# Query words, query projection and values reordered at the start of a top-k attention stage

**Trace summary.** One profiled execution on the slowest core, in us unless ns is written; L12 is line 12 of the kernel. 1 busy time (PEld: TensorE's weight loads), 2 busy tenths in 40 slices (PEclk: granted clock), 3 DMA queues, 4 the chain that ended last, 5 costly groups with the idle time before them and its releaser, 6 DMA issues. The chain is left out here.

```text
span 954.3 us, 16734 instructions
## 1 busy us (share of the span) xinstructions
PE 838.4 (88%) x5486; PEld 590.4 (62%) x5486; DVE 791.0 (83%) x1749; ACT 555.4 (58%) x1225; POOL 463.9 (49%) x459
## 2 busy tenths in 40 slices
PE   4778999999999999999999889989985785688897
PEld 3556677777677767777777667746553633345555
DVE  6978999999999999999888989786679878856752
ACT  3657877777778777777867667312123382552321
POOL 2146677676776655545544434545223122424652
PEclk9979999999999999999999999999997787899999
DMA  7013443343433432222333122422204113402122
GB/s 265 29 30 109 139 132 115 114 132 117 138 113 105 137 106 68 77 81 96 103 89 89 50 84 67 150 78 79 89 34 102 31 17 52 144 0 67 56 91 78
DMA packets 52662, 87.16 MB, mean 91 GB/s; under 512 B 5824, under 2 KB 23744, under 8 KB 51808
## 3 DMA queue, kind: packets, MB, share of 16 engines
q1 hardware_dynamic: 43360, 73.50, 26.0%
q10 hardware_dynamic: 9216, 12.59, 3.6%
HBM read 70.67 MB, written 15.40 MB: 90 GB/s over the span
## 5 line engine op out<-in xcount | busy, mean ns | idle before, releaser
L616 PE MATMUL bank<-hTs,wA 128*128 128x512 bf16 x768 | 180.1, 382 | 0.5 <-DVE u L1866 0.5
L2445 POOL TENSOR_TENSOR xbuf<-xbuf,dec 128x384 f32<-128x384 f32 x64 | 53.4, 834 | 211.7 <-ACT xbuf L1338 169.6
L1866 DVE SCALAR_TENSOR_TENSOR u<-bank,chn,u 128x511 f32<-128x511 f32 (+2 forms) x192 | 142.8, 744 | 3.5
L616 PEld LDWEIGHTS bank<-hTs,wA 128*128 128x128 bf16 x768 | 75.5, 99 | 83.4 <-issue 5.0
L688 PE MATMUL bank<-wB,yb 128*128 128x256 f32 x512 | 121.1, 380 | 0.7 <-DVE acc L1822 0.7
L688 PEld LDWEIGHTS bank<-wB,yb 128*128 128x128 f32 x512 | 92.5, 190 | 11.2 <-issue 1.1
L2455 POOL TENSOR_TENSOR yb<-yv,gs 128x512 f32<-128x512 f32 x64 | 81.8, 1277 | 14.1 <-DVE yv L1893 13.9
L767 PE MATMUL bank<-Mm,xbuf 128*128 128x128 f32 x512 | 71.8, 284 | 18.7 <-DVE yv L1893 17.5
L767 PEld LDWEIGHTS bank<-Mm,xbuf 128*128 128x128 f32 x512 | 65.9, 196 | 30.1 <-issue 21.2
L1348 ACT ACTIVATE rel<-csb,cs 128x128 f32<-128x128 f32 x256 | 82.4, 416 | 0.0
L1338 ACT ACTIVATE xbuf<-bank,dtv 128x128 f32<-128x128 f32 x256 | 72.8, 372 | 14.1 <-PE bank L733 14.1
(11 more groups left out here) (277 smaller groups left out, 1854.1 us busy)
## 6 DMA issues: line engine op xcount, KB each, us to landing
csb<-csd SPq DMA_DIRECT2D x64, 256.0 KB, 3.5
wA<-in_win SPq DMA_DIRECT2D x32, 256.0 KB, 4.4
wAd<-wA ACTq DMA_DIRECT2D x32, 256.0 KB, 4.4
wA<-wAd SPq DMA_DIRECT2D x32, 256.0 KB, 3.7
wB<-in_wob SPq DMA_DIRECT2D x8, 512.0 KB, 6.0
wBd<-wB ACTq DMA_DIRECT2D x32, 128.0 KB, 4.3
wB<-wBd SPq DMA_DIRECT2D x8, 512.0 KB, 5.5
sS<-cbd SPq DMA_DIRECT2D x16, 256.0 KB, 3.4
```

The source lines that it names most:

```text
L616: last = nc.tensor.matmul(out, wpart(a, kt), hpart(c, kt), start=n == 0, stop=n == 5)
L1866: nc.vector.scalar_tensor_tensor(out=u[:, n % 2, d:S], in0=bank[0][:, 0:S - d], scalar=chn[:, hid, 3 - d:4 - d], in1=u[:, n % 2, d:S], op0 ...
```

**Old kernel.**

| what | value |
|---|---|
| median of 3 runs | 957.22 us (955.15 to 957.28) |
| the profiled execution, its span | 956.11 us, 954.3 us |
| busy share PE, DVE, ACT, POOL | 88%, 83%, 58%, 49% |
| the attention stage, by the timeline | about 707 to 857 us |
| TensorE idle ahead of turning batch 0's codes | 7.54 us, ended by VectorE's code (L2264) |

**Task.**

```python
# B, S, D = 2, 512, 256; H = 128 heads of one query and one key number, dv = 2, k = 32
q    = einsum('bsd,hd->bhs', x, Wq)
keys = einsum('bsd,hd->bhs', x, Wk)
v    = einsum('bsd,ed->bse', x, Wv).reshape(B, S, H, dv).transpose(0, 2, 1, 3)
k_idx = argsort(keys, axis=-1)                      # per head, over the 512 tokens
top_keys, bot_keys = the k largest, the k smallest  # and top_vals, bot_vals with them
attn_top = softmax(q[..., None] * top_keys[:, :, None, :], axis=-1)
attn_bot = softmax(q[..., None] * bot_keys[:, :, None, :], axis=-1)
out = where(q > 0, attn_top @ top_vals, attn_bot @ bot_vals)
return einsum('bsd,ed->bse', out.transpose(0, 2, 1, 3).reshape(B, S, H * dv), Wo)
```

**Change tried.** GpSimd waits with batch 0's query words until VectorE has normalised batch 1's rows, and with the third word of batch 1 until batch 0's codes are there. Batch 1's queries are projected and copied out ahead of its keys. The turned keys of batch 0 go ahead of the turned rows of batch 1 on TensorE. The first half of batch 1's values is projected ahead of the turned codes, the second half stays behind them.

```diff
 # TensorE, keys_queries(b)
-                    if b:
-                        pe.wait_ge(q["a_qkc"], 2 * b - 1)
-                    for m in (1, 0):
+                    for m in ((1, 0), (0, 1))[b]:
+                        if b and m:
+                            pe.wait_ge(q["a_qkc"], 1)
 # TensorE, the order of the stage
+                for m in range(2):
+                    turned_keys(0, m, bank[3 + m]).then_inc(q["a_kT"], 1)
                 for ft in range(KT):
                     turned_rows(2, 1, ft, bank[(2, 7)[ft]])
-                for m in range(2):
-                    turned_keys(0, m, bank[3 + m]).then_inc(q["a_kT"], 1)
                 keys_queries(1)
...
                 less_piece(0, "a_p0")
                 pe.wait_ge(q["gm_done"], 4)
+                values(1, 0, bank[1])
                 turned_codes(0)
                 less_piece(1, "a_p2")
                 pe.wait_ge(q["a_cTc"], 1)
-                for half in range(2):
-                    last = values(1, half, bank[1 + half])
-                last.then_inc(q["a_v"], 1)
+                values(1, 1, bank[2]).then_inc(q["a_v"], 1)
 # ScalarE, keys_queries(b)
-                    act.wait_ge(q["a_qk"], 2 * b + 1)
-                    nc.scalar.activation(ks[:, b, :], bank[1][:, :], ACT.Copy).then_inc(q["a_qkc"], 1)
-                    act.wait_ge(q["a_qk"], 2 * b + 2)
+                    if b == 0:
+                        act.wait_ge(q["a_qk"], 1)
+                        nc.scalar.activation(ks[:, 0, :], bank[1][:, :], ACT.Copy).then_inc(q["a_qkc"], 1)
+                    act.wait_ge(q["a_qk"], (2, 3)[b])
...
                     last.then_inc(q["a_qr"], 1)
+                    if b:
+                        act.wait_ge(q["a_qk"], 4)
+                        nc.scalar.activation(ks[:, 1, :], bank[1][:, :], ACT.Copy).then_inc(q["a_qkc"], 1)
 # GpSimd, heads()
                 for b in range(B):
                     pool.wait_ge(q["a_qr"], b + 1)
+                    if b == 0:
+                        pool.wait_ge(q["xh_done"], 2 * B + 2)
                     then(nc.gpsimd.tensor_tensor(qrest[:], qr[:, b], qp[:, b, 0], ALU.subtract))
                     then(nc.gpsimd.tensor_copy(qp[:, b, 1], qrest[:]))
+                    if b:
+                        pool.wait_ge(q["a_code"], 1)
                     nc.gpsimd.tensor_tensor(qp[:, b, 2], qrest[:], qp[:, b, 1], ALU.subtract).then_inc(q["a_qw"], 1)
```

**After the run.** Run time went down by 0.8%.

| what | before | after |
|---|---|---|
| median of 4 runs | 957.21 us (955.15 to 957.28) | 948.91 us (947.93 to 950.15) |
| ratio, 95% interval | | 0.992 (0.9891 to 0.9948) |
| the profiled execution, its span | 956.11 us, 954.3 us | 950.15 us, 948.2 us |
| row statistics (L1636, after L1639) to the end of batch 0's one-hots | 45.83 us | 37.65 us |

What follows compares the result with a forecast made beforehand. VectorE was taken to set the pace where the change acts, stretched by GpSimd's query words: 8.9 us of stalls less 1.0 us gives 7.9 us, 7.4 counted at the end; 957.2 - 7.4 = 949.8 us, range 946.5 to 954.3 us.

Steps and rivals of the forecast that it cites:

- The stalls in the roots: Batch 1's row roots: three 128x4 VectorE operations stand still beside GpSimd's query words, 4.4 us, which the change wins back.
- The stalls in the end of the choice: Batch 0's hits and scans beside batch 1's words: about 2.6 us lost in two hits, 1.9 us in two scans.
- The rounds: Batch 0's maxima and replacements read one stream, no second operand or fast copy, so run unhindered beside GpSimd's words.
- the strongest way to the other side: Rounds also stand still beside GpSimd: all 8.9 us return, third word adds 1.0 us, about 958.3 us; no separate chance given.
- The third word: Batch 1's third word falls beside the turning of codes and first one-hots; may cost half its 2 us, 1.0 us.
- the 0.5 us taken off for losses behind the stretch: From the stretch to the kernel's end: of about 7.9 us net, 7.4 us counted at the end.
- batch 1's words to fit beside the rounds: With queries projected early, batch 1's first two words fit beside batch 0's rounds, where batch 0's words also move.
- The values projected ahead of the codes: Batch 1's values on TensorE, ahead of the turned codes: they use TensorE's idle time; no size given.

**Why the prediction was right.**

**The cause.** The kernel became faster, 957.21 to 948.91 us, because GpSimd's operations on the query words no longer run beside VectorE operations that they stop. With these words cut to 8 of 512 tokens in the kernel before, and nothing else changed, it took 947.71 us against 955.75 us on the same chip (ratio 0.9929, interval 0.9904 to 0.9953), and the stretch from batch 1's row statistics to the end of batch 0's one-hots lost 9.0 us. With GpSimd's two new waits alone it took 948.21 us (0.9935, interval 0.9906 to 0.9963); with the new order of TensorE and ScalarE alone 955.67 us (1.0005, interval 0.9975 to 1.0036).

**The stalls in the roots.** The roots are the short 128x4 operations ahead of batch 1's normalised rows. The prediction put 4.4 us on three of them that were stretched (2.05, 0.89 and 1.97 us for 0.16). After, none is longer than 0.17 us, and from the start of the row statistics to the start of the normalised rows VectorE needs 6.43 in place of 10.85 us: 4.4 us.

**The stalls in the end of the choice.** The hits mark the chosen keys and the scans count them. The prediction put 2.6 us on the two hits and 1.9 us on the two scans; they lost 2.75 us (3.50 to 0.75) and 1.92 us (4.25 to 2.33). From the first hit to the end of the scans took 7.67 us before and 3.00 us after: 4.7 us, for 4.5.

**The rounds.** The rounds are the four times that VectorE takes the next eight keys, each a maximum and a replacement. The prediction expected these to run on beside the words, since each reads one stream without a fast copy; the strongest way to the other side was that they too would stand still. They didn't: 1.28 us a pair of maxima, 0.68 us a replacement, with one of GpSimd's operations beside them or not. One stream alone is not the reason, since the hit reads one too and stood still. It passes its 512 f32 elements in 0.42 us alone, a maximum or a replacement in 0.68 us; that this higher rate is what makes the hit stand still fits the prediction's words, but no run shows it. For that other side the prediction worked out 958.3 us, which is a slip: the third word can't stretch the scans and also cost 1.0 us at the one-hots, so by its own terms 957.2 - 1.9 + 1.0 gives 956.3 us.

**The third word.** GpSimd's last operation for batch 1, a subtraction of 2.1 us that makes the third word, now falls beside the first one-hots. The prediction gave it 1.0 us, half of its length; half was a guess. The first one-hot ended 1.2 us late: 1.3 us of the subtraction were left when it began. 0.3 us was won back ahead of it, at the turning of the codes, and net this took 0.9 us of the 9.1 us that the codes had gained. With the wait for this word alone taken out of the kernel after, the one-hots fell back to 13.06 us and the hits rose to 2.59 us.

**The sum.** 4.4 + 4.5 - 1.0 = 7.9 us were predicted for the stretch, and 8.2 us were measured there (4.4 + 4.7 - 0.9); 7.4 us were predicted for the end, and 8.3 us measured. Whether the 0.5 us taken off for losses behind the stretch was right stays open: the interval of the measured gain is 5.0 to 10.4 us, and against 955.75 us, the median of 17 further runs of the kernel before, the gain would be 6.8 us. That the gain passes on agrees with TensorE's waits: in both traces it stood waiting for one-hots ahead of batch 0's last gathers (2.69 us before, 1.10 us after).

**What it credited to the wrong part.** It took batch 1's words to fit beside the rounds because their queries were projected early. Half of that came from the waits: these take the stall from the normalised rows, and with it TensorE turns and projects sooner and faster. GpSimd's first operation for batch 1 followed the end of the normalised rows by 9.9 us before, by 8.9 us with the new order alone, by 8.2 us with the waits alone, and by 6.5 us after. Of the 4.7 us won in hits and scans 3.6 us came with the waits alone. In the stretch the new order is worth 1.1 us on top of the waits (38.75 against 37.65 us), on balance all in the hits; in the total it doesn't show (948.21 us with the waits alone, 948.91 us with both, and the intervals overlap). The values projected ahead of the codes weren't tried by themselves. After, TensorE waited 1.38 us for the codes and turned them in 0.40 us; with the waits alone it waited 5.63 us and needed 0.58 us.

The Trainium skill, "SBUF — State Buffer", section "SBUF: two separate sides", says that VectorE and GpSimd share a pair of ports as an exclusive lock: a GpSimd operation, or a VectorE operation in a two-port mode or (against a GpSimd operation that reads SBUF) with two SBUF inputs, whichever begins first, holds it for the whole instruction, and the other is fully blocked. The traces agree: the root operation with two SBUF inputs that began 0.09 us behind a GpSimd subtraction of 2.13 us took 2.05 us and ended with it; the first hit, which has one f32 input, began 0.08 us behind another, took 2.33 us where it takes 0.42 us alone, and ended 0.3 us behind it. The Trainium skill, "VectorE: DVE Perf Modes", section "Two Vector instructions with no wait between them", counts the replacement as two instructions of one input each. Its 0.68 us beside GpSimd's operations agrees with an operation that doesn't ask for the pair.

**What to carry to other kernels.**

When one operation of VectorE takes ten times what its neighbours of the same line take, look at what GpSimd was doing and whether both end together; such a stall costs what is left of GpSimd's operation, however small VectorE's is. Two waits that slide GpSimd's work beside VectorE operations that don't mind it were worth 7.1 of the 8.2 us that the stretch lost here; the work itself stayed. Where such a place can't be found, the price comes near the sum of GpSimd's durations, for short neighbours and long ones alike: the 0.16 us roots lost 4.4 us to 5.3 us of GpSimd's work, the hits and scans of 0.4 to 1.2 us lost 4.7 us to 5.4 us. It is less when VectorE waits for another engine anyway: the third word, 2.13 us long, began while TensorE turned the codes and cost 1.2 us.

**What the runs showed of the hardware.**

**A stalled VectorE slowed TensorE's clock too.** Before, TensorE waited 5.66 us for the normalised rows, and the windows view shows the granted clock at 0.50, the 1.2 GHz level, when it began again; after, it waited 0.37 us and kept the 2.4 GHz level. TensorE's matmuls that turn batch 1's rows, before and after, and then two windows of before and two of after (busy time of each engine, granted clock, DMA):

```profile
721.44 1.97 PE L541 MATMUL bank<-cst,oc 128*128 128x128 f32 x8 [5.66 <-DVE oc L1671]
```

```profile
720.86 1.09 PE L541 MATMUL bank<-cst,oc 128*128 128x128 f32 x8 [0.37 <-DVE oc L1674]
```

```profile
720.00:722.00 2.00, 0.56 (x3) 0.56 (x4) 2.00 (x6) 0.00 (x0) 0.00 (x0) 0.50 0.62 258
722.00:724.00 2.00, 2.00 (x11) 2.00 (x10) 2.00 (x6) 1.33 (x2) 0.00 (x0) 0.50 0.34 135
```

```profile
720.00:724.00 4.00, 2.53 (x15) 1.60 (x14) 4.00 (x11) 2.44 (x7) 2.98 (x2) 1.00 0.00 0
724.00:728.00 4.00, 2.98 (x8) 1.20 (x7) 4.00 (x11) 3.63 (x8) 3.04 (x3) 1.00 0.20 84
```

These eight matmuls took 1.97 us in the two traces with the roots stalled, before and with the new order of TensorE and ScalarE alone (waits of 5.66 and 4.80 us ahead of them). They took 1.09 us in the other four: after, with GpSimd's two waits alone, with its words cut to 8 tokens, and after with the third word issued at once (waits of 0.36 to 1.28 us). With the new order alone the projection behind them took 6.19 us, against 3.70 us after. So the stall had a second price on another engine: it delayed batch 1's queries, and with them the words.

**Who begins first sets who waits.** Where GpSimd began first, one VectorE operation took the whole stall: of the 64 one-hots only the first was stretched, to 1.49 us from 0.31 us, and GpSimd's own operations were hardly longer for meeting VectorE, 2.12 to 2.19 us for a full subtraction in all traces that have one. The other way round it is GpSimd that waits. In batch 1's choice, which the change leaves as it was, a scan began 0.05 us ahead of a GpSimd subtraction. The scan took 1.22 us, as it does alone, and the subtraction 2.12 us instead of 1.15 us; then the second scan, which began while the subtraction ran, took 2.12 us instead of 1.19 us. The timeline of after:

```profile
781.30 1.15 POOL L2575 TENSOR_TENSOR words<-OH,words 128x512 bf16<-128x512 f32 x1
...
785.21 3.25 DVE L2255 TENSOR_TENSOR_SCAN hTs<-acc 128x512 f32<-128x512 f32 x2
...
785.26 2.12 POOL L2575 TENSOR_TENSOR words<-OH,words 128x512 bf16<-128x512 f32 x1
```

So stalls of the same kind remain after the change: batch 1's two scans take 3.25 us where batch 0's take 2.33 us, and its two hits 1.91 us where batch 0's take 0.75 us. What these cost at the end no run shows.
